# New places for side work, and a layer norm's sums of squares taken as one row of 512

### What does this kernel compute?

```python
def _ln(v): return (v - mean(v, over channels)) * rsqrt(var(v, over channels) + 1e-6)

def layer0(x):                       # three 768 x 768 channel mixes, per pixel
    h = gelu(_ln(W1 @ x + b1) * g1 + beta1)
    h = gelu(_ln(W2 @ h + b2) * g2 + beta2)
    return W3 @ h + b3

def layer1(x):                       # one gate per channel and image
    return x * hardsigmoid(W @ mean(x, over pixels) + b)

x = x + layer0(group_norm(x))        # 32 groups of 24 channels
x = x + layer1(group_norm(x))
```

### What was edited?

The sums of squares are taken the other way round: `sqsum` moves, and a single column of ones is the weight, so that one matmul leaves 512 sums in one partition. VectorE scales this row into partition 0 of `bc`, a new transfer turns it into 128 partitions by 4, and the rest is as before. Both sums stand earlier in the next job (`small_at`). The side work of the odd image (its group norms, the squeeze and the gate, the output scaling) is placed elsewhere, mostly earlier. At the start, the first image's statistics come ahead of the bias sums, the combinations of W1 and W2 go from GpSimd to VectorE, W2's and W3's pieces are turned and made at other steps, and W2's chunks wait only for their own pieces.

```diff
@@ small_at
     if n > 0 and fast(n - 1):
-        found += [(2, 1, ("ln0", n - 1)), (3, 1, ("ln1", n - 1))]
+        found += [(1, 2, ("ln0", n - 1)), (3, 0, ("ln1", n - 1))]
...
     if r == 0:
-        first = 1 if q > 0 else 5
-        found += [(first, 1, ("gx1", 2 * q + 1)), (first + 1, 1, ("gx2", 2 * q + 1))]
         if q > 0:
-            found += [(2, 1, ("yg1", 2 * q - 1)), (3, 1, ("yg2", 2 * q - 1))]
+            found += [(1, 2, ("gx1", 2 * q + 1)), (2, 1, ("gx2", 2 * q + 1))]
+            found += [(2, 2, ("yg1", 2 * q - 1)), (3, 1, ("yg2", 2 * q - 1))]
+        else:
+            found += [(6, 1, ("gx1", 1)), (6, 2, ("gx2", 1))]
@@ ln_sum (TensorE)
-                for b in range(BLK):
-                    mm = nc.tensor.matmul(small[:, b:b + 1], sqsum[:, tile, b:TOK:BLK], ones[:, 0:1], start=True,
-                                          stop=True)
-                mm.then_inc(ln_made, 1)
+                nc.tensor.matmul(small[0:1, :], ones[:, 0:1], sqsum[:, tile, :], start=True, stop=True).then_inc(ln_made, 1)
@@ ln_var (VectorE)
-                nc.vector.tensor_scalar(lnv[:, tile, :], small[:, 0:BLK], 1.0 / C, EPS_LN,
-                                        ALU.mult, ALU.add).then_inc(ln_read, 1)
+                nc.vector.tensor_scalar(bc[0:1, tile, :], small[0:1, :], 1.0 / C, EPS_LN, ALU.mult, ALU.add) \
+                    .then_inc(ln_read, 1)
@@ SyncE: at k = 2 turn_var(0); k = 3 store_rstd(0), turn_var(1), spread_rstd(0); k = 4 store_rstd(1), spread_rstd(1)
+            def turn_var(n, tile):
+                sp.wait_ge(ln_read, 2 * fasts(n) + tile + 1)
+                sp.dma_start(lnv[:, tile, :], bc[0:1, tile, :]).then_inc(v_turned[tile], 16)
@@ ln_rstd (GpSimd)
-                pool.wait_ge(ln_read, 2 * fasts(n) + tile + 1)
+                pool.wait_ge(v_turned[tile], 16 * (fasts(n) + 1))
@@ job_fast (VectorE), r == 0
                         t_sum(n, 2)
-                        low(n, 2)
                         if r == 0:
+                            gn_spread(0, 2 * q + 1)
                             y_stats(n - 1, 3)
                             gn_mean_y(prev)
-                            gn_spread(0, 2 * q + 1)
-                        if r == 1 and q > 0:
-                            squeeze(prev, 4, 6)
+                        low(n, 2)
...
@@ load_chunk (SyncE)
                     if q == 0 and layer == 1:
-                        wait_pieces(sp, N_W2 - 1)
+                        wait_pieces(sp, 2 * FAST + W2_PIECES.index(ORDER[c]))
@@ vector, start
+            for i in range(4):
+                x_stats_here(0, i)
+            gn_mean_x(0)
+            gn_spread(0, 0)
...
             dve.wait_ge(vec_loaded, 8 * 16)
-            for i in range(4):
-                x_stats_here(0, i)
-            gn_mean_x(0)
```

More of the change, by code:

```diff
@@ L132, in small_at @@
     if r == 0:
-        first = 1 if q > 0 else 5
-        found += [(first, 1, ("gx1", 2 * q + 1)), (first + 1, 1, ("gx2", 2 * q + 1))]
         if q > 0:
-            found += [(2, 1, ("yg1", 2 * q - 1)), (3, 1, ("yg2", 2 * q - 1))]
+            found += [(1, 2, ("gx1", 2 * q + 1)), (2, 1, ("gx2", 2 * q + 1))]
+            found += [(2, 2, ("yg1", 2 * q - 1)), (3, 1, ("yg2", 2 * q - 1))]
+        else:
+            found += [(6, 1, ("gx1", 1)), (6, 2, ("gx2", 1))]
     return found
 W2_PIECES = ["W11", "W12", "W22", "S1", "S3", "S2", "S4"]
[L144 to L148, removed]
+W2_TURN = {(0, 7, 1): (0, 1), (1, 1, 0): (2, 3), (1, 3, 2): (4, 5), (1, 4, 1): (6, 7), (1, 5, 1): (8, 9),
+           (1, 6, 1): (10, 11)}
+W2_TAKE = {(0, 7): (0, 1), (1, 1): (2, 3), (1, 3): (4, 5), (1, 4): (6, 7), (1, 6): (10, 11)}
+W2_MAKE = {(1, 1): (0, 3), (1, 2): (3, 7), (1, 4): (7, 10), (1, 5): (10, 14), (1, 6): (14, 17), (1, 7): (17, 21)}
+W2_STORE = {(1, 2): 3, (1, 3): 7, (1, 5): 10, (1, 6): 14, (1, 7): 17}
 W3_JOB = 2
+W3_MAKE = {0: 0, 1: 1, 2: 2, 3: 4, 4: 6, 5: 8, 6: 10, 7: 12}
 STAGES = 4
@@ L236, in stage, with half_bank @@
             return place_.rearrange("p (h o) -> p h o", h=2)
+        def half_bank(no):
+            if no < 12:
+                return "small" if no % 2 else "turn"
+            return "turn" if no % 2 or no == 12 else "small"
         def half_at(no):
-            return (small if no % 2 else turn)[:, 0:HC]
+            return {"small": small, "turn": turn}[half_bank(no)][:, 0:HC]
         def xs_plane(t):
@@ L247, in program @@
                   sqsum[:].rearrange("p a n -> p (a n)")[:, 0:C], sq_flat[:, 0:C], sq_flat[:, C:2 * C]]
-        rows_b = [xs[:, HW * (r % 2):HW * (r % 2) + C] for r in range(T)]
+        rows_b = [xs[:, 0:C], xs[:, C:2 * C], xs[:, 2 * C:3 * C], rows_a[2], xs[:, 0:C], xs[:, C:2 * C]]
         lw_all = rows(place(PAIRS, "Xa"))
@@ L262, in program @@
         lw_loaded = [sem(f"lw_loaded{r}") for r in range(T)]
+        v_turned = [sem(f"v_turned{i}") for i in range(TILES)]
         r_stored = [sem(f"r_stored{i}") for i in range(TILES)]
@@ L422, in store_pieces, with store_rstd @@
                 return max(first, end)
-            def spread_rstd(n, tile):
+            def turn_var(n, tile):
+                sp.wait_ge(ln_read, 2 * fasts(n) + tile + 1)
+                sp.dma_start(lnv[:, tile, :], bc[0:1, tile, :]).then_inc(v_turned[tile], 16)
+            def store_rstd(n, tile):
                 count = fasts(n)
@@ L427, in spread_rstd @@
                 sp.dma_start(r_dram[tile].rearrange("(p b) -> p b", p=P), lnr[:, tile, :]).then_inc(r_stored[tile], 16)
+            def spread_rstd(n, tile):
+                count = fasts(n)
                 sp.wait_ge(r_stored[tile], 16 * (count + 1))
@@ L430, in spread_rstd @@
                 if role(n) == 0 and n > 0:
-                    sp.wait_ge(z_ready, 6 * (image_of(n) - 1))
+                    sp.wait_ge(z_ready, 6 * image_of(n))
                 sp.dma_start(bc[:, tile, :], r_dram[tile].partition_broadcast(P)).then_inc(bc_loaded[tile], 16)
@@ L454, in load_lw @@
                         sp.wait_ge(xstat_ready, 24 * (q + 2))
-                    elif r >= 2:
-                        sp.wait_ge(z_ready, T * im + r - 1)
+                    elif r >= 4:
+                        sp.wait_ge(z_ready, T * im + r - 3)
                     sp.dma_start(lw_row(im, r), lw_v[:, r, :]).then_inc(lw_loaded[r], 16)
@@ L473, in _ @@
                         store_w1(k)
-                    if n == 1 and k in (3, 4):
-                        spread_rstd(0, k - 3)
+                    if n == 1:
+                        if k == 2:
+                            turn_var(0, 0)
+                        if k == 3:
+                            store_rstd(0, 0)
+                            turn_var(0, 1)
+                            spread_rstd(0, 0)
+                        if k == 4:
+                            store_rstd(0, 1)
+                            spread_rstd(0, 1)
                     if n == 1 and k == 6:
@@ L481, in _ @@
                     if n == W3_JOB:
-                        pieces = store_pieces(pieces, N_W2 + 2 * (k - 1))
+                        pieces = store_pieces(pieces, N_W2 + W3_MAKE[k - 1])
                     if n == W3_JOB + 1 and k == 1:
@@ L488, in _ @@
                         for i in range(2 * FAST if n == 1 and k == FAST else last, last if held else last + 1):
+                            if i == 2 * FAST + 2:
+                                pieces = store_pieces(pieces, N_W2)
                             if i >= FAST:
@@ L492, in _ @@
                         load_chunk(32 * (q + 1) + {1: 0, 6: 1, 7: 2, 8: 3}[k])
-                    if n > 1 and fast(n - 1) and k in (3, 4):
-                        spread_rstd(n - 1, k - 3)
+                    if n > 1 and fast(n - 1):
+                        if k == 2:
+                            turn_var(n - 1, 0)
+                        if k == 3:
+                            store_rstd(n - 1, 0)
+                            turn_var(n - 1, 1)
+                            spread_rstd(n - 1, 0)
+                        if k == 4:
+                            store_rstd(n - 1, 1)
+                            spread_rstd(n - 1, 1)
                     if (r, k) == (3, 2):
@@ L500, in _ @@
                         load_x(2 * q + 2)
-                    if (r, k) == (0, 3) and q > 0:
+                    if (r, k) == (0, 2) and q > 0:
                         load_x(2 * q + 1)
@@ L517, in _ @@
                         if k == 2:
-                            load_lw(2 * q - 1, 0, 2)
+                            load_lw(2 * q - 1, 0, 4)
                         if k == 4:
                             spread_means(2 * q - 1)
[L521 to L524, removed]
+                        if k == 6:
+                            load_lw(2 * q - 1, 4, 6)
             for o in range(T):
@@ L577, in turn_half @@
                 pe.wait_ge(raw_loaded, 16 * loaded)
-                claim("small" if no % 2 else "turn", half_used, no + 1)
+                claim(half_bank(no), half_used, no + 1)
```

(151 more changed lines are left out.)

### What did one profiled run look like?

One profiled execution on the slowest core, in us unless ns is written; L12 is line 12 of the kernel. 1 busy time (PEld: TensorE's weight loads), 2 busy tenths in 40 slices (PEclk: granted clock), 3 DMA queues, 4 the chain that ended last, 5 costly groups with the idle time before them and its releaser, 6 DMA issues.

```text
span 2515.0 us, 27066 instructions
## 1 busy us (share of the span) xinstructions
PE 2361.6 (94%) x10260; PEld 1957.9 (78%) x10260; DVE 1758.2 (70%) x1935; ACT 1342.8 (53%) x1416; POOL 741.5 (29%) x444
## 2 busy tenths in 40 slices
PE   4769999999999999999999999999999999999995
PEld 3658887788877887888878888778887788788884
DVE  6776587775867668776677748777577766777655
ACT  2666435664357643576246743566535664357621
POOL 3353301462024420345003630146202442034510
PEclk9979999999999999999999999999999999999997
DMA  5668738767386755776477673877738675567723
GB/s 190 249 205 298 235 130 313 238 232 247 128 300 216 234 204 198 250 246 244 138 270 261 211 239 121 320 236 240 242 128 305 212 237 204 205 244 244 263 72 119
DMA packets 165873, 557.46 MB, mean 222 GB/s; under 512 B 23280, under 2 KB 31728, under 8 KB 132464
## 3 DMA queue, kind: packets, MB, share of 16 engines
q1 hardware_dynamic: 140592, 508.52, 58.0%
q10 hardware_dynamic: 25152, 47.21, 5.8%
HBM read 483.94 MB, written 71.74 MB: 221 GB/s over the span
## 4 chain that ended last, share of the span: by engine, by line
PE 50%; DVE 16%; ACT 12%; DMA 9%; issue 6%; POOL 5%; ACTq 1%; SPq 0%; POOLq 0%; DVEq 0%
PE products L639 16%; PE products L642 16%; PE products L641 15%; POOL sqsum L938 5%; DMA r_dram<-scal 4%; ACT a_hi L709 3%; DVE grp L1040 3%; DMA bc<-r_dram 2%; ACT sq L699 2%; DVE grp L1049 2%; PE small L551 2%; DVE a_lo L1014 2%; ACT grp L686 2%; ACT grp L731 2%; ACT grp L716 2%
## 5 line engine op out<-in xcount | busy, mean ns | idle before, releaser
L639 PE MATMUL products<-a_hi,wr 128*128 128x512 f32 x3168 | 1263.0, 399 | 60.3 <-ACT grp L686 23.8
L642 PE MATMUL products<-a_lo,wr 128*128 128x512 f32 x3168 | 1247.7, 394 | 0.0
L641 PE MATMUL products<-a_hi,wr 128*128 128x512 f32 x3168 | 1246.9, 394 | 0.0
L1014 DVE TENSOR_TENSOR a_lo<-grp,a_hi 128x1536 fp32r<-128x1536 f32 x288 | 543.5, 1887 | 427.4 <-ACT a_hi L709 425.2
L709 ACT ACTIVATE a_hi<-grp 128x1536 fp32r<-128x1536 f32 x288 | 426.5, 1486 | 654.3 <-PE products L642 461.4
L639 PEld LDWEIGHTS products<-a_hi,wr 128*128 128x128 f32 x3168 | 605.5, 191 | 194.7 <-issue 46.4
L642 PEld LDWEIGHTS products<-a_lo,wr 128*128 128x128 f32 x3168 | 603.2, 190 | 129.9
L641 PEld LDWEIGHTS products<-a_hi,wr 128*128 128x128 f32 x3168 | 604.3, 191 | 122.5
L938 POOL TENSOR_TENSOR sqsum<-sqsum,sq 128x512 f32<-128x512 f32 x256 | 450.5, 1760 | 194.3 <-ACT sq L699 179.3
L716 ACT ACTIVATE grp<-grp,vec 128x512 f32<-128x512 f32 x384 | 284.1, 806 | 167.7 <-DVE grp L1060 167.7
L1060 DVE TENSOR_TENSOR grp<-grp,bc 128x1536 f32<-128x1536 f32 x128 | 228.1, 1793 | 94.8 <-DMA bc<-r_dram 94.8
(11 more groups left out here) (100 smaller groups left out, 809.5 us busy)
## 6 DMA issues: line engine op xcount, KB each, us to landing
wr<-w_dram SPq DMA_DIRECT2D x249, 1152.0 KB, 6.7
grp<-in_x SPq DMA_DIRECT2D x64, 768.0 KB, 10.0
grp<-in_x SPq DMA_DIRECT2D x32, 1536.0 KB, 12.1
out<-grp ACTq DMA_DIRECT2D x60, 768.0 KB, 6.1
xs<-in_x SPq DMA_DIRECT2D x42, 512.0 KB, 6.2
bc<-r_dram SPq DMA_DIRECT2D x64, 256.0 KB, 5.0
xs<-in_L_conv_W SPq DMA_DIRECT2D x42, 384.0 KB, 7.7
sq<-in_L_conv_W SPq DMA_DIRECT2D x32, 384.0 KB, 4.2
```

The costliest lines, as they stand in the source:

```text
L639: nc.tensor.matmul(acc, hi, a_hi[:, a, c, :], start=(fresh and c == 0), stop=False, skip_group_check=True)
L641: nc.tensor.matmul(acc, lo, a_hi[:, a, c, :], start=False, stop=False, skip_group_check=True)
L642: mm = nc.tensor.matmul(acc, hi, a_lo[:, a, c, :], start=False, stop=(c == HALF - 1), skip_group_check=True)
L1014: nc.vector.tensor_tensor(a_lo[:, m % OPS], operand(n, j), a_hi[:, m % OPS].bitcast(F32), ALU.subtract) \
```

### What were the times without the change?

| | |
|---|---|
| time, median of 3 | 2514.11 us (2513.65 to 2515.33) |
| the profiled execution's own time; its span | 2516.77 us; 2515.0 us |
| TensorE matmuls busy | 2361.6 us (94%) |
| VectorE, ScalarE, GpSimd busy | 1758.2, 1342.8, 741.5 us |
| TensorE busy from 0 to 50, 50 to 100, 100 to 150, 150 to 200 us | 18.94, 41.07, 41.40, 27.54 us |
| longest TensorE waits at the start, each once | vec load and first sums 15.6 us; a weight load 14.4 us; raw W3 load 8.1 us; first statistics 7.2 us; an eviction 6.9 us |
| VectorE waiting for the spread factors (`bc`) | 94.8 us in 20 waits |

### What was predicted before the run?

TensorE, busy for 2361.6 of 2515.0 us, was taken to bound the kernel; gains of 45 + 25 + 15 + 15 less 10 for new stalls make 90 us, so 2424 us, range 2388 to 2468.

### What happened to the run time?

New time over old: 1.0374, so slower.

The changed kernel takes 2603.15 us (2602.37 to 2621.61), the kernel before 2514.11 us beside it: a ratio of 1.0374, with a 95% interval of 1.0344 to 1.0405. It is slower by 89 us. The profiled execution of after took 2621.61 us, the longest of its five, with a span of 2619.9 us.

The account below looks back on a forecast made before the run.

Parts of the forecast that it names:

- allowance for new stalls: Layer-norm sums close behind GpSimd's adds and a longer way to the normalisation: 10 us taken off the gain.
- The other side: TensorE waits 2 us per layer-norm sum, late factors delay evictions 1.5 us a job: near 2590 us; chance of slower 0.06.
- The first term: Layer norm's sums: one 512-column matmul for eight one-column passes saves about 0.7 us x 64 = 45 us.
- The second term: Odd image's group-norm sums: TensorE's 29.2 us of waits for VectorE mostly go, 25 us gained.
- 15 us of clock: Stretches behind the group-norm sums' waits: half the 4.6 us a pair lost to lowered clock regained over seven pairs.
- The third term: Kernel start: earlier statistics and finer waits for W2's pieces give about 15 us.

### Why was the prediction wrong?

The main cause is the place of the layer norm's sums. Putting only the two places back, from the third plane of step 1 and the first of step 3 to the second planes of steps 2 and 3, took the changed kernel from 2603.15 to 2503.94 us, 0.5% faster than the kernel before. TensorE's waits before these sums fell from 88.4 to 15.8 us with it, and the mean granted clock of the profiled execution rose from 0.953 to 0.971.

- **The step that failed is the allowance for new stalls.** The prediction saw that both sums would stand "close behind GpSimd's adds" and that the factors would come later, and took off 10 us for it. Waits before the sums went from 4.7 to 88.4 us, waits for VectorE's eviction adds from 10.9 to 78.5 us: 151 us in place of 10. The room could have been counted in the trace before. The path from the second eviction add over a square, two adds on GpSimd, a second square in the same buffer and three more adds takes 16.2 us (482.73 to 498.91). From the end of the product that this add takes, the old place leaves two steps and 36 products, 90 products of 0.227 us (from one start to the next in the timeline) or 20.4 us; the new place leaves 72, or 16.3 us. Nothing was left for an add that comes late, and in the changed kernel one came 6.1 us after its product (464.41 to 470.50), behind VectorE's wait of 9.34 us for the factors: TensorE stood 1.28 us for the bank and 4.06 us at the sum. All 30 waits are at the first of a job's two sums, the one that moved by 18 products. Nor did the earlier sums bring the factors earlier: VectorE waited 94.8 us for them before, 201.7 us in the changed kernel, and 148.2 us with the old places.
- **The other side was named, at 2590 us, and given a chance of 0.06.** It had 2 us of wait at each of 64 sums, and evictions held up by late factors; measured are 30 waits of 2.9 us on average, and late eviction adds for another 68 us. The mechanism was right for the sums, and late factors do stand ahead of the late add of the second job. In the pair's first job, where the longest waits are, it was another transfer.
- **The odd image's squeeze** is that second cause. Its six gate rows now all stand in the pair's first job, three of them ahead of the second eviction add (before, rows 0 to 3 stood behind adds of this job and rows 4 and 5 in the next), and it reads means that go through HBM. Their 3 KB store is issued at 704.86, and the load that waits for it only at 721.12, 16.3 us later; VectorE waits 10.44 us and TensorE 9.04 us in that pair. Before, the same two issues were 6.2 us apart in a pair (422.01 and 428.17), and the squeeze ran after the add; VectorE's waits for these means were 0.9 us in all, now 71.8 us. What is new is the queue: 4 x 768 KB of image, 4 x 384 KB of gate rows and 2 x 1,152 KB of weights, 6.9 MB, are issued in the 6 us ahead of it; before, the image stood 10 us ahead (412.04) and one chunk of weights 4 us (417.97). The Trainium skill, DMA: Bandwidth & Descriptors, section "Two DMAs through the same engine are not ordered", says that within one queue of one DMA engine descriptors start in order; the 16.3 us behind 6.9 MB agree with that. No run moved these loads back, so the queue as the reason for the late store is argued from the rows. Putting the squeeze's rows 0 to 3 behind the second add gained 30 us alone and 14 us beside the old places of the sums; the wait only moved to the next add, ahead of which all six rows still stood. Leaving the store and the load of the odd images' means out of that last kernel gained 33 us more. The full old order of the squeeze was not run.
- **The first term, 0.7 us saved at each of 64 sums, was right in size and counted whole by mistake.** A sum of one row of 512 now holds the next product for 0.95 us, the eight passes before for 1.65. With the early places kept, the old form cost 30 us more (2633.11 us). With the old places and the squeeze behind the add, the old form was no slower at all (2481.71 against 2489.62 us): with the row and its transfer VectorE waits 149.0 instead of 107.9 us for the factors, and TensorE's waits are 31 us longer. So the row is not what made the kernel slow, and in the better order it is worth nothing that these runs resolve.
- **The second term, 25 us of waits at the group norm's sums, held in the trace**: 29.2 us became 15.8, of which 15.2 are one wait at the start; no run undid this move alone. The 15 us of clock behind them did not come: the clock of the changed kernel is lower, not higher.
- **The third term, 15 us from earlier statistics and finer waits at the start, held in the trace**: TensorE is busy for 20 us more of the first 200 us (149.3 against 128.95); no run undid the start alone.
- **The clock makes up most of the rest.** The profiled executions, from which the waits are read, are 104.9 us apart (2619.9 and 2515.0 us). Gains of 45 + 25 + 20 us and new waits of 151 us leave 61 us, so 44 us are missing. The same products keep TensorE busy for 2267.3 us, before for 2243.1 us, and the sums' passes for 80.4 us, with the old places for 65.3 us: 39 us together, while the mean granted clock fell from 0.972 to 0.953. After a 4.37 us wait at a sum the trace has a stretch of 4 us at a granted clock of 0.50, that is 1.2 GHz, and that sum itself takes 1.87 us instead of 1.02. The Trainium skill, TensorE: Matmul & The Clock Gate, Part 1, gives 1.2 and 2.4 GHz as the two levels of a gate that follows how busy TensorE has been; the trace agrees. No run changed the clock alone.

### What carries over to other kernels?

Before a reader is moved earlier, count the room from the work that starts its chain: the chain's length from the trace, against what the bounding engine does up to the new place. Where both are 16 us, as here, every late start stalls the bounding engine, and it pays again in clock. Work that waits for a round trip through HBM should not stand ahead of an eviction in the same engine's queue. A small transfer issued behind large ones can take as long as they do (16 us here), so issue it before them or keep its reader far away.

### What did the runs show that was not expected?

The store of 3 KB of means took from 1.4 to 16.2 us from issue to landing within one run (median 3.2 us): 1.4 us with no other issue on SyncE's queue in the 30 us ahead of it, 16.2 us behind 6.9 MB. VectorE's scaling of 512 sums took 0.67 us as one row of one partition and 0.16 us as 4 columns of 128 partitions. And a sum that holds TensorE for 0.7 us less, 64 times, on the engine that is busy for 93% of the span, changed the time by nothing that these runs resolve once the sums are at their old places and the squeeze's rows 0 to 3 behind the add: 0.9897 (0.9877 to 0.9916) of the kernel before with it, 0.9876 (0.9856 to 0.9895) without.

The profile of the changed kernel around the wait of 4.37 us at a sum: the sum itself, then stretches (us, busy by engine, granted clock, DMA share, GB/s):

```profile
432.97 1.87 PE L582 MATMUL small<-sqsum,ones 128*1 128x512 f32 x2 [4.37 <-POOLq L971]
...
424.00:428.00 4.00, 4.00 (x20) 3.30 (x19) 3.97 (x5) 4.00 (x4) 2.95 (x2) 1.00 0.58 205
428.00:433.00 5.00, 0.63 (x4) 0.23 (x3) 3.46 (x2) 3.54 (x6) 4.62 (x2) 0.85 0.93 359
433.00:437.00 4.00, 4.00 (x7) 1.88 (x8) 3.88 (x3) 2.00 (x3) 2.39 (x2) 0.50 0.09 35
437.00:441.00 4.00, 4.00 (x16) 3.20 (x15) 0.74 (x2) 3.05 (x5) 3.06 (x2) 0.83 0.28 69
```

The level falls during the wait, stands at 0.50 while TensorE works again to 437 us, and comes back within the stretch after that.
